# Exponentials, weight splits, a rotation, a cosine product and the split of k at other places in slots 2 to 6 of a linear-attention layer

## The chip, the cores and the metric

The kernel runs on one core of one Trainium2 chip. The metric is the device time of one execution in microseconds (us), lower is better. The profile shows one execution: its span runs from the first to the last instruction, and the time of the same execution as the metric counts it is a little longer.

## The reference

Causal linear attention with 16 query heads and 4 key/value heads of width 128 over 1024 positions of width 256, then layer norm, a gated feed-forward part with ternary weights, and layer norm again. What the change touches is the attention part:

```python
q = (x @ Wq.T).reshape(bsz, seq_len, H, HD).transpose(0, 2, 1, 3)     # H = 16, HD = 128
k = (x @ Wk.T).reshape(bsz, seq_len, KVH, HD).transpose(0, 2, 1, 3)   # KVH = 4
v = (x @ Wv.T).reshape(bsz, seq_len, KVH, HD).transpose(0, 2, 1, 3)
q = q * cos + _rotate_half(q) * sin
k = k * cos + _rotate_half(k) * sin
qf = jax.nn.elu(q) + 1.0
kf = jax.nn.elu(k) + 1.0
# for every position s, in order:
state = state + k_s[..., :, None] * v_s[..., None, :]
z = z + k_s
num = jnp.einsum('bhe,bhed->bhd', q_s, state)
den = jnp.einsum('bhe,bhe->bh', q_s, z)[..., None] + EPS
# out = num / den, then out @ Wo.T, residual, layer norm, feed-forward part
```

## The kernel before

**Tiling.** The 1024 positions are 4 pairs of two chunks of 128. A pair has 5 units: unit 5*pair is k (4 key heads), units 5*pair+1 to 5*pair+4 are q of the query heads of key head 0 to 3. Attention runs over 32 slots, 8 per pair: slot n is pair n // 8, key head (n % 8) // 2, chunk n % 2.

**Splits.** A float32 matrix that goes through a fast product is split in two parts: ScalarE copies the high part (`split_weight`, `q_high`, `k_high`, `split_attn` there), and VectorE or GpSimd subtracts it for the low part (`q_low`, `k_low`, `split_weight` on GpSimd; `split_weight` for pieces V and 6, and `split_attn`, on VectorE). Weight pieces are K, Q0 to Q3 and V, then 6 to 9, the four quarters of Wo. `HIGH` lists the order in which ScalarE splits them, and `wait_split` turns a piece into a semaphore count by it. Tile names: `w_hi`, `w_lo`, `wo_hi`, `wo_lo` are weights, `q_hi`, `q_lo` a slot's q, `kt_hi`, `kt_lo` a pair's k, `at_hi`, `at_lo` a slot's attention output.

**One unit u on its way.** TensorE projects it (`project`, L407). ScalarE copies its halves crosswise to `by_sin` (`swap_halves`, two instructions at L709). Then VectorE writes `by_cos` (`times_cos`, L981, from PSUM) and GpSimd multiplies `by_sin` by the sine (`times_sin`, L1400), both as soon as the halves are swapped. VectorE adds the two (`rotated`, L988), ScalarE takes the exponential (`exps`, L765), VectorE finishes the feature (`feature`, L999). ScalarE and GpSimd split it per slot (`q_high`, then `q_low` at L1405). The buffers `by_cos`, `by_sin`, `qf` are two deep. `project(u, 0)` waits for `times_cos(u - 1)`, since the PSUM banks are shared.

**One slot n.** TensorE runs `scores(n)` (L479, needs `q_low(n)`), `items(n)` (projections of later units), `out_project(n - 2)` (L532, needs VectorE's `split_attn(n - 2)`), in slots 6 and 7 of a pair a turn of k, `turn_attn(n - 1)` (L517) and `attend(n)` (L498 to L504, needs `mask(n)`). VectorE's slot starts with `split_attn(n - 2)` (L1088), `normalise(n - 1)` (L1072 to L1082) and `mask(n)` (L1066), and then does its steps of the units. ScalarE's slot starts with `split_attn(n - 2)`, GpSimd's with `q_low(n + 1)`. In pair 0 each of the units 5, 6 and 7 is in hand together with the splits of Wo.

**Order.** Each engine runs its instructions in the order in which the function `slot` of its block writes them, and waits on semaphores counted by the other engines. An instruction that waits holds back everything behind it on its engine. Nothing is reordered at run time.

Of the kernel before, what the change touches and what calls it, by code (L numbers as in the profile page):

```python
# [44 lines left out]
def build(nc, x_seq, x_t, wq_t, wk_t, wv_t, wo_t, w1_t, w3_t, w2_t, tables, out):  # L45
    with ExitStack() as ctx:
# [213 lines left out]
        def unit(pair, r):  # L260
            return UNITS * pair + r
# [2 lines left out]
        K, Q0, Q1, Q2, V, Q3 = range(6)  # L264
        PIECES = [wk_t] + [wq_t[:, g * GW:(g + 1) * GW] for g in range(3)] + [wv_t, wq_t[:, 3 * GW:]]
        SLOT = {K: 0, Q0: 1, V: 2, Q1: 3, Q2: 4, Q3: 5, 6: 6, 7: 3, 8: 4, 9: 5}
        HIGH = [K, Q0, Q1, Q2, Q3, 6, 7, 8, V, 9]
        BY_POOL = [K, Q0, Q1, Q2, Q3, 7, 8, 9]
        BY_DVE = [6, V]
        PIECE_OF_UNIT = [K, Q0, Q1, Q2, Q3]  # L270
# [436 lines left out]
        def _(act):  # L707
# [10 lines left out]
            def split_weight(i):  # L718
                loaded(act, i)
                copy(split_piece(i)[0], raw_piece(i)).then_inc(a_w, 1)  # L720
# [57 lines left out]
            def k_high(pair):  # L778
                act.wait_ge(v_qf, unit(pair, 0) + 1)
                if pair >= 2:  # L780
                    act.wait_ge(p_sc, 8 * (pair - 1))
                copy(kt_hi[pair % 2][:, :, :], kft[:, :, :]).then_inc(a_kh, 1)
# [65 lines left out]
            def slot(n):  # L848
                pair, j = divmod(n, 8)
                nxt = unit(pair + 1, 0)  # L850
                more = pair + 1 < PAIRS
                if n >= 2:
                    split_attn(n - 2)
                if j == 0 and pair:
                    exps(unit(pair, 2))
                if (n == 3) if pair == 0 else (j == 2):
                    exps(unit(pair, 3))
                if j == 4:
                    exps(unit(pair, 4))
                if j == 5 and more:  # L860
                    exps(nxt)
                if j == 6 and more:
                    exps(nxt + 1)
                    k_high(pair + 1)
                if 0 < n < SLOTS - 1:
                    q_high(n + 1)
                if j == 0:
                    swap_halves(unit(pair, 3))
                if j == 0 and pair:
                    copy_v(2 * pair + 1)  # L870
                if n == 2:
                    split_x(1)
                if (n == 2) if pair == 0 else (j == 1):
                    swap_halves(unit(pair, 4))
                if j == 2 and more:
                    copy_v(2 * pair + 2)
                if j == 3 and more:
                    swap_halves(nxt)
                if j == 4 and more:
                    swap_halves(nxt + 1)  # L880
                if j == 6 and more:
                    swap_halves(nxt + 2)
                if n == 1:
                    split_weight(6)
                if n == 2:
                    split_weight(7)
                if n == 3:
                    split_weight(8)
                    split_weight(V)
                if n == 4:  # L890
                    split_weight(9)
                if n == 10:
                    sum_weights()
                if j == 4 and pair == PAIRS - 1:
                    split_x1(pair - 1, at_ps)
                if j == 5 and 0 < pair < PAIRS - 1:
                    split_x1(pair - 1, misc_ps)
                if j in (6, 7) and more:
                    copy_k(2 * pair + j - 4, misc_ps)
                if j == 7 and pair + 2 < PAIRS:  # L900
                    split_x(pair + 2)
                if not more and j >= 2:
                    i = 2 * (j - 2)
                    tanh(i)
                    tanh(i + 1)
                    split_gate(i)
                    split_gate(i + 1)
                if n == 30:
                    normalise(0, 0)
                    normalise(0, 1)  # L910
# [51 lines left out]
        def _(dve):  # L962
# [253 lines left out]
            def slot(n):  # L1216
                pair, j = divmod(n, 8)
                nxt = unit(pair + 1, 0)
                more = pair + 1 < PAIRS
                if n >= 2:  # L1220
                    split_attn(n - 2)
                if n:
# [30 lines left out]
                        rotated(3)  # L1253
                        times_cos(4)
                if j == 3:
                    if pair == 0:
                        feature(3)
                    if pair == 0 or not more:
                        rotated(unit(pair, 4))
                    if more:  # L1260
                        times_cos(nxt)
                    if pair:
                        make_x1(pair - 1)
                    if pair == 1:
                        make_scales()
                if j == 4:
                    feature(unit(pair, 4))
                    if more and pair:
                        rotated(nxt)
                    if more:  # L1270
                        times_cos(nxt + 1)
                    if pair == 0:
                        rotated(nxt)
                if j == 5:
                    if more:
                        feature(nxt)
# [3 lines left out]
                    if 0 < pair < PAIRS - 1:  # L1280
                        split_x1(pair - 1, misc_ps)
                if j == 6:
                    if more:
                        feature(nxt + 1)
                        if pair == 2:
                            ternary(0, raw1)
                        times_cos(nxt + 2)
# [90 lines left out]
        def _(pool):  # L1378
# [50 lines left out]
            def slot(n):  # L1429
                pair, j = divmod(n, 8)  # L1430
                nxt = unit(pair + 1, 0)
                more = pair + 1 < PAIRS
                if j == 3 and pair:
                    power(pair - 1)
                if n + 1 < SLOTS:
                    q_low(n + 1)
                if n == 0:
                    split_weight(Q3)
                if (n == 1) if pair == 0 else (j == 0):
                    times_sin(unit(pair, 3))  # L1440
                if (n == 2) if pair == 0 else (j == 1):
                    times_sin(unit(pair, 4))
                if n == 2:
                    split_weight(7)
                if j == 3 and more:
                    times_sin(nxt)
                if n == 3:
                    split_weight(8)
                if j == 4 and more:
                    times_sin(nxt + 1)  # L1450
                if n == 4:
                    split_weight(9)
                if j == 6 and more:
                    times_sin(nxt + 2)
                if n == 3:
                    wait_split(pool, K)
                    wait_split(pool, Q0)
                    nc.gpsimd.memset(v1_odd[:, :, :, HD:VS], 1.0).then_inc(g_set, 1)
                if j == 6 and more:
                    k_low(pair + 1)  # L1460
                if not more and j >= 2:
                    i = 2 * (j - 2)
                    gate_low(i)
                    gate_low(i + 1)
                if n == 29:
                    power2(0)
# [54 lines left out]
```

## Time and profile before

| | us |
|---|---|
| median of 3 runs | 276.08 |
| range of the 3 runs | 275.77 to 276.47 |
| the profiled execution, as the metric counts it | 276.16 |
| its span in the trace | 274.3 |

In the views of the trace, a row of the timeline gives start, duration, engine, line, operation, tiles (out<-in, buffer numbers left out) and, in brackets, how long the engine was idle before it and what ended that. The next instruction of VectorE, ScalarE or GpSimd may start up to 0.1 us before the end of the one before, which is how the profile draws a full queue. PE is TensorE, DVE is VectorE, ACT is ScalarE, POOL is GpSimd.

### The profile page before, as it was taken

What the parts mean: (1) busy time and instruction counts of PE and PEld (TensorE: products, weight loads), DVE (VectorE), ACT (ScalarE), POOL (GpSimd) and SP (SyncE); (2) the same over time, 40 slices, a digit from 0 to 9 for tenths busy, and PEclk for the clock granted to TensorE, in tenths of its full rate; (3) what the DMA queues carried; (4) which work ended last, traced back from release to release, by engine and by line L of the source; (5) the groups of instructions that cost most, each with busy time, mean ns of one, the idle gap of its engine ahead of it and who ended that gap; (6) DMA issues with size and microseconds to landing.
All of it is one profiled execution on the core that took longest, in us unless ns stands there. A gap on an engine that the chain in (4) does not pass through costs nothing.

```text
span 274.3 us, 5363 instructions
## 1 busy us (share of the span) xinstructions
PE 260.1 (95%) x2040; PEld 247.8 (90%) x2040; DVE 222.6 (81%) x405; ACT 151.6 (55%) x226; POOL 145.6 (53%) x98
## 2 busy tenths in 40 slices
PE   8989799879999999999999999999999999999991
PEld 8958599878899999999999999999999999999980
DVE  2887997699995878988958789899988869547883
ACT  4588855956473765564725355647264453433652
POOL 0688787994844525518445355184654334222652
PEclk9999999999999999999999999999999999999998
DMA  6962350108200010000000000000000000100012
GB/s 224 314 224 101 96 175 1 40 0 270 76 0 2 0 41 1 2 0 2 1 0 2 1 2 0 4 0 2 0 0 2 0 2 0 42 0 2 1 38 76
DMA packets 9032, 11.99 MB, mean 44 GB/s; under 512 B 518, under 2 KB 6448, under 8 KB 9008
## 3 DMA queue, kind: packets, MB, share of 16 engines
q1 hardware_dynamic: 8864, 11.53, 12.9%
q8 instruction: 16, 0.26, 0.4%
q10 hardware_dynamic: 144, 0.13, 0.1%
q14 instruction: 8, 0.07, 0.1%
HBM read 10.61 MB, written 1.05 MB: 43 GB/s over the span
## 4 chain that ended last, share of the span: by engine, by line
PE 78%; DVE 8%; issue 3%; DMA 3%; ACT 3%; POOL 2%; SPq 1%; POOLq 0%; DVEq 0%; ACTq 0%
PE ps L407 18%; PE ps L532 15%; PE ps L498 9%; PE ps L500 9%; PE ps L479 8%; PE ps L568 6%; PE ps L517 5%; DMA raw_ffn<-wq_t 3%; PE ps L437 3%; PE ps L597 2%; PE ps L504 2%; DVE by_cos L988 2%; PE ps L454 1%; ACT by_sin L709 1%; POOL w_lo L1382 1%
## 5 line engine op out<-in xcount | busy, mean ns | idle before, releaser
L1405 POOL TENSOR_TENSOR q_lo<-qf,q_hi 128x512 fp32r<-128x512 f32 x31 | 47.4, 1529 | 35.9 <-ACT q_hi L709 35.9
L1400 POOL TENSOR_TENSOR by_sin<-by_sin,cos_sin 128x1024 f32<-128x1024 f32 x18 | 45.0, 2502 | 33.7 <-ACT by_sin L709 33.7
L709 ACT ACTIVATE by_sin<-ps 64x1024 f32<-64x1024 f32 (+1 forms) x40 | 39.1, 977 | 27.7 <-PE ps L407 27.3
L407 PE MATMUL ps<-xc_lo,w_hi 128*128 128x256 f32 x144 | 41.1, 285 | 2.4 <-POOL w_lo L1382 1.3
L500 PE MATMUL ps<-state,qf 128*128 128x129 f32 x224 | 43.3, 275 | 0.0
L407 PE MATMUL ps<-xc_hi,w_lo 128*128 128x256 f32 x144 | 40.7, 282 | 0.0
L407 PE MATMUL ps<-xc_hi,w_hi 128*128 128x256 f32 x144 | 40.6, 282 | 0.0
L532 PE MATMUL ps<-wo_hi,at_lo 128*128 128x256 f32 x124 | 35.0, 283 | 2.0 <-DVE at_lo L1088 2.0
L981 DVE TENSOR_TENSOR by_cos<-ps,cos_sin 128x1024 f32<-128x1024 f32 x18 | 22.0, 1222 | 16.5 <-ACT by_sin L709 16.5
L1426 POOL TENSOR_TENSOR w_hi<-by_cos,w_hi 114x256 fp32r<-114x256 f32 (+1 forms) x23 | 16.7, 737 | 34.3 <-ACT w_hi L709 34.2
L532 PE MATMUL ps<-wo_lo,at_hi 128*128 128x256 f32 x124 | 34.8, 281 | 0.0
L532 PE MATMUL ps<-wo_hi,at_hi 128*128 128x256 f32 x124 | 34.7, 280 | 0.0
L500 PEld LDWEIGHTS ps<-state,qf 128*128 128x128 f32 x224 | 34.0, 192 | 0.0
L407 PEld LDWEIGHTS ps<-xc_lo,w_hi 128*128 128x128 f32 x144 | 27.4, 190 | 5.5 <-issue 4.7
L988 DVE SCALAR_TENSOR_TENSOR by_cos<-by_cos,by_sin 128x1024 f32<-128x1024 f32 x18 | 30.4, 1686 | 0.0
L407 PEld LDWEIGHTS ps<-xc_hi,w_hi 128*128 128x128 f32 x144 | 27.5, 191 | 0.9
L1088 DVE TENSOR_TENSOR at_lo<-ps,at_hi 128x512 fp32r<-128x512 f32 x31 | 21.2, 683 | 7.9 <-ACT at_hi L709 7.9
L407 PEld LDWEIGHTS ps<-xc_hi,w_lo 128*128 128x128 f32 x144 | 27.5, 191 | 0.0
L765 ACT ACTIVATE qf<-by_cos,neg_one 128x1024 f32<-128x1024 f32 x15 | 17.3, 1151 | 16.9 <-PE ps L504 11.4
L532 PEld LDWEIGHTS ps<-wo_hi,at_lo 128*128 128x128 f32 x124 | 23.6, 191 | 2.5 <-DVE at_lo L1088 2.4
L709 ACT ACTIVATE at_hi<-ps 128x512 fp32r<-128x512 f32 x31 | 18.3, 590 | 13.3 <-PE ps L517 13.2
L498 PE MATMUL ps<-raw,probs 128*128 128x129 f32 x128 | 24.8, 275 | 0.0
(135 smaller groups left out, 687.4 us busy)
## 6 DMA issues: line engine op xcount, KB each, us to landing
raw_ffn<-wo_t SPq DMA_DIRECT2D x4, 512.0 KB, 3.5
raw_ffn<-wq_t SPq DMA_DIRECT2D x3, 512.0 KB, 10.1
raw_ffn<-w_t SPq DMA_DIRECT2D x2, 682.0 KB, 5.0
xt<-x_t SPq DMA_DIRECT2D x4, 256.0 KB, 7.3
cos_sin<-tables SPq DMA_DIRECT2D x4, 256.0 KB, 4.1
x_all<-x_seq SPq DMA_DIRECT2D x1, 1024.0 KB, 6.6
out<-x_all SPq DMA_DIRECT2D x7, 128.0 KB, 1.7
raw_ffn<-w_t SPq DMA_DIRECT2D x1, 570.0 KB
```

Of the source, the lines that this page charges most:

```text
L407: last = nc.tensor.matmul(dst[:, h, :], wp[:, k, h * P:(h + 1) * P], xp[:, k, :], start=(k == 0 and m == 0), stop=(k == KT - 1 and m == 2))
L479: last = nc.tensor.matmul(score_ps, kp, qp, start=(m == 0), stop=(m == 2))
L498: last = nc.tensor.matmul(o, probs[:, h * P:(h + 1) * P], values, start=True, stop=chunk == 0)
L500: last = nc.tensor.matmul(o, qf[(GROUPS * pair + g) % 2][:, h, c * P:(c + 1) * P], state[:, g, 0:VW], start=False, stop=True)
L532: last = nc.tensor.matmul(y_ps[:, c, :], ap[:, h * P:(h + 1) * P], wp[:, hh, :], start=(hh == 0 and m == 0 and c == 0), stop=(hh == HEADS ...
L709: return nc.scalar.activation(out_ap, in_ap, ACT.Copy)
L765: nc.scalar.activation(dst, by_cos[u % 2][:, :, :], ACT.Exp, bias=neg_one[:, :]).then_inc(a_ex, 1)
L981: nc.vector.tensor_tensor(by_cos[u % 2][:, :, :], unit_ps(u), table(pair, 0), ALU.mult).then_inc(v_cos, 1)
L988: nc.vector.scalar_tensor_tensor(by_cos[u % 2][:, :, :].rearrange(flat), by_cos[u % 2][:, :, :].rearrange(flat), 1.0, by_sin[u % 2][:, :, ...
L1088: nc.vector.tensor_tensor(lo, at_ps, hi.bitcast(F32), ALU.subtract).then_inc(v_al, 1)
L1400: nc.gpsimd.tensor_tensor(by_sin[u % 2][:, :, :], by_sin[u % 2][:, :, :], sin, ALU.mult).then_inc(g_sin, 1)
L1405: nc.gpsimd.tensor_tensor(q_lo[n % 2][:, :, :], qf[(GROUPS * pair + g) % 2][:, :, c * P:(c + 1) * P], q_hi[n % 2][:, :, :].bitcast(F32), A ...
```

## The change

It moves instructions in slots 2 to 6. No instruction is added or dropped, and TensorE's order and the DMA queue's are the same.

- ScalarE: the high splits of weight pieces 7 and 8 go ahead of `swap_halves(4)` in slot 2 (before: behind `copy_v(2)` in slot 2, and in slot 3). Piece 9 goes from slot 4 to slot 3, piece V from slot 3 to slot 4 behind `q_high(5)`, and `HIGH` follows. `exps(3)` goes ahead of `split_attn(1)`. `k_high(1)` goes behind `swap_halves(7)`.
- VectorE: `feature(3)` goes ahead of `split_attn(1)` at the start of slot 3. In slot 4 `rotated(5)` goes ahead of `feature(4)` and `times_cos(6)`. In slot 6 `times_cos(7)` goes ahead of `feature(6)`.
- GpSimd: the low split of piece 7 goes ahead of `times_sin(4)` in slot 2.

The table of the order (line 267):

```diff
-        HIGH = [K, Q0, Q1, Q2, Q3, 6, 7, 8, V, 9]
+        HIGH = [K, Q0, Q1, Q2, Q3, 6, 7, 8, 9, V]
```

ScalarE's `slot`:

```diff
+                if n == 3:
+                    exps(3)
                 if n >= 2:
                     split_attn(n - 2)
...
-                if (n == 3) if pair == 0 else (j == 2):
+                if j == 2 and pair:
                     exps(unit(pair, 3))
...
                     exps(nxt + 1)
-                    k_high(pair + 1)
+                    if pair:
+                        k_high(pair + 1)
...
                 if n == 2:
                     split_x(1)
+                    split_weight(7)
+                    split_weight(8)
...
+                if n == 4:
+                    split_weight(V)
                 if j == 4 and more:
                     swap_halves(nxt + 1)
...
-                if n == 2:
-                    split_weight(7)
                 if n == 3:
-                    split_weight(8)
-                    split_weight(V)
-                if n == 4:
                     split_weight(9)
+                if n == 6:
+                    k_high(1)
```

VectorE's `slot`:

```diff
+                if n == 3:
+                    feature(3)
                 if n >= 2:
                     split_attn(n - 2)
...
                 if j == 3:
-                    if pair == 0:
-                        feature(3)
...
                 if j == 4:
+                    if pair == 0:
+                        rotated(nxt)
                     feature(unit(pair, 4))
...
-                    if pair == 0:
-                        rotated(nxt)
...
                 if j == 6:
-                    if more:
+                    if pair == 0:
+                        times_cos(7)
+                        feature(6)
+                    elif more:
                         feature(nxt + 1)
```

GpSimd's `slot`:

```diff
+                if n == 2:
+                    split_weight(7)
                 if (n == 2) if pair == 0 else (j == 1):
                     times_sin(unit(pair, 4))
-                if n == 2:
-                    split_weight(7)
```

Where the instructions stand, in three places. ScalarE, slots 2 and 3, before (`by_sin0` is `swap_halves(4)`, `raw` is `copy_v(2)`, `wo_hi` are pieces 7 and 8, `w_hi` is V, `qf0` is `exps(3)`, `q_hi0` is `q_high(4)`, `by_sin1` is `swap_halves(5)`):

```order
L709 ACTIVATE by_sin0<-ps 64x1024 x2
L709 ACTIVATE raw<-ps 128x4x128
L709 ACTIVATE wo_hi<-raw_ffn 128x1024
L709 ACTIVATE at_hi<-ps 128x512
L765 ACTIVATE qf0<-by_cos1,neg_one 128x1024
L709 ACTIVATE q_hi0<-qf0 128x512
L709 ACTIVATE by_sin1<-ps 64x1024 x2
L709 ACTIVATE wo_hi<-raw_ffn 128x1024
L709 ACTIVATE w_hi<-raw 128x1024
L709 ACTIVATE at_hi<-ps 128x512
```

and now (the one `wo_hi` here is piece 9; 7 and 8 stand ahead of these rows):

```order
L709 ACTIVATE by_sin0<-ps 64x1024 x2
L709 ACTIVATE raw<-ps 128x4x128
L765 ACTIVATE qf0<-by_cos1,neg_one 128x1024
L709 ACTIVATE at_hi<-ps 128x512
L709 ACTIVATE q_hi0<-qf0 128x512
L709 ACTIVATE by_sin1<-ps 64x1024 x2
L709 ACTIVATE wo_hi<-raw_ffn 128x1024
L709 ACTIVATE at_hi<-ps 128x512
```

The exponential stands before the split of the attention output, and two weight splits fewer stand between them and the next ones.

VectorE, slot 4, before (`probs` is `mask(4)`, `qf1` is `feature(4)`, `by_cos0<-ps` is `times_cos(6)`, `by_cos1` is `rotated(5)`, `at_lo` is `split_attn(3)` of slot 5):

```order
L1066 TENSOR_TENSOR probs<-ps,const 128x512
L999 SCALAR_TENSOR_TENSOR qf1<-qf1,by_cos0 128x1024
L981 TENSOR_TENSOR by_cos0<-ps,cos_sin1 128x1024
L988 SCALAR_TENSOR_TENSOR by_cos1<-by_cos1,by_sin1 128x1024
L1088 TENSOR_TENSOR at_lo<-ps,at_hi 128x512
```

and now (the changed file has these lines four further down):

```order
L1070 TENSOR_TENSOR probs<-ps,const 128x512
L992 SCALAR_TENSOR_TENSOR by_cos1<-by_cos1,by_sin1 128x1024
L1003 SCALAR_TENSOR_TENSOR qf1<-qf1,by_cos0 128x1024
L985 TENSOR_TENSOR by_cos0<-ps,cos_sin1 128x1024
L1092 TENSOR_TENSOR at_lo<-ps,at_hi 128x512
```

The rotation of unit 5 went from the third place behind the mask to the first.

VectorE, slot 6, before (`qf0` is `feature(6)`, `by_cos1<-ps` is `times_cos(7)`, `at_lo` is `split_attn(5)` of slot 7):

```order
L1066 TENSOR_TENSOR probs<-ps,const 128x512
L999 SCALAR_TENSOR_TENSOR qf0<-qf0,by_cos0 128x1024
L981 TENSOR_TENSOR by_cos1<-ps,cos_sin1 128x1024
L1088 TENSOR_TENSOR at_lo<-ps,at_hi 128x512
L1072 TENSOR_SCALAR den<-ps 128x4
```

and now:

```order
L1070 TENSOR_TENSOR probs<-ps,const 128x512
L985 TENSOR_TENSOR by_cos1<-ps,cos_sin1 128x1024
L1003 SCALAR_TENSOR_TENSOR qf0<-qf0,by_cos0 128x1024
L1092 TENSOR_TENSOR at_lo<-ps,at_hi 128x512
L1076 TENSOR_SCALAR den<-ps 128x4
```

The product and the feature changed places, both still ahead of the low split of slot 5's attention output.

## Rows read from the trace of the kernel before

**Rows 1.** The page: span, busy time by engine, and PE's busy tenths in 40 slices.

```profile
span 274.3 us, 5363 instructions
...
PE 260.1 (95%) x2040; PEld 247.8 (90%) x2040; DVE 222.6 (81%) x405; ACT 151.6 (55%) x226; POOL 145.6 (53%) x98
...
PE   8989799879999999999999999999999999999991
```

**Rows 2.** Timeline of PE, slots 4 to 8: start, duration, instruction, [idle before it].

```profile
48.16 0.47 PE L479 MATMUL ps<-q_hi,kt_lo 128*128 128x512 f32 x1
...
50.01 0.35 PE L407 MATMUL ps<-xc_lo,w_hi 128*128 128x256 f32 x1 [0.91 <-issue]
...
55.83 0.47 PE L479 MATMUL ps<-q_hi,kt_lo 128*128 128x512 f32 x1
...
56.61 0.35 PE L407 MATMUL ps<-xc_lo,w_hi 128*128 128x256 f32 x1
...
59.81 0.39 PE L532 MATMUL ps<-wo_hi,at_lo 128*128 128x256 f32 x1 [1.55 <-DVE at_lo L1088]
...
63.80 0.47 PE L479 MATMUL ps<-q_hi,kt_lo 128*128 128x512 f32 x1
...
66.57 0.39 PE L532 MATMUL ps<-wo_hi,at_lo 128*128 128x256 f32 x1 [0.41 <-DVE at_lo L1088]
...
69.97 0.48 PE L479 MATMUL ps<-q_hi,kt_lo 128*128 128x512 f32 x1
...
71.16 0.36 PE L407 MATMUL ps<-xc_lo,w_hi 128*128 128x256 f32 x1 [0.24 <-DVE by_cos L981]
...
76.88 0.48 PE L479 MATMUL ps<-q_hi,kt_lo 128*128 128x512 f32 x1
```

**Rows 3.** Timeline of DVE, slots 2 to 7.

```profile
37.74 2.32 DVE L988 SCALAR_TENSOR_TENSOR by_cos<-by_cos,by_sin 128x1024 f32<-128x1024 f32 x1
...
39.99 1.21 DVE L981 TENSOR_TENSOR by_cos<-ps,cos_sin 128x1024 f32<-128x1024 f32 x1
...
45.72 1.21 DVE L988 SCALAR_TENSOR_TENSOR by_cos<-by_cos,by_sin 128x1024 f32<-128x1024 f32 x1
...
56.37 2.79 DVE L988 SCALAR_TENSOR_TENSOR by_cos<-by_cos,by_sin 128x1024 f32<-128x1024 f32 x1
...
62.48 2.29 DVE L988 SCALAR_TENSOR_TENSOR by_cos<-by_cos,by_sin 128x1024 f32<-128x1024 f32 x1
...
65.84 0.68 DVE L1088 TENSOR_TENSOR at_lo<-ps,at_hi 128x512 fp32r<-128x512 f32 x1
...
67.51 0.68 DVE L1066 TENSOR_TENSOR probs<-ps,const 128x512 f32<-128x512 f32 x1
```

**Rows 4.** Timeline of POOL, slots 2 to 7.

```profile
37.19 1.78 POOL L1405 TENSOR_TENSOR q_lo<-qf,q_hi 128x512 fp32r<-128x512 f32 x1
...
48.61 2.38 POOL L1400 TENSOR_TENSOR by_sin<-by_sin,cos_sin 128x1024 f32<-128x1024 f32 x1 [0.55 <-ACT by_sin L709]
...
55.67 2.40 POOL L1400 TENSOR_TENSOR by_sin<-by_sin,cos_sin 128x1024 f32<-128x1024 f32 x1
...
58.03 3.38 POOL L1382 TENSOR_TENSOR wo_lo<-raw_ffn,wo_hi 128x1024 fp32r<-128x1024 f32 x1
...
61.37 2.32 POOL L1405 TENSOR_TENSOR q_lo<-qf,q_hi 128x512 fp32r<-128x512 f32 x1
...
67.51 1.29 POOL L1405 TENSOR_TENSOR q_lo<-qf,q_hi 128x512 fp32r<-128x512 f32 x1 [3.81 <-ACT q_hi L709]
```

**Rows 5.** Timeline of ACT, slots 2 to 6.

```profile
39.88 0.60 ACT L709 ACTIVATE raw<-ps 128x512 f32<-128x512 f32 x1
...
64.81 1.16 ACT L765 ACTIVATE qf<-by_cos,neg_one 128x1024 f32<-128x1024 f32 x1 [2.29 <-DVE by_cos L988]
...
65.87 1.04 ACT L709 ACTIVATE kt_hi<-kft 128x1024 fp32r<-128x1024 f32 x1
...
67.45 2.06 ACT L709 ACTIVATE by_sin<-ps 64x1024 f32<-64x1024 f32 x2
```

## The prediction

> **What bounds the kernel now.** I read the page first, then the timelines of the four engines in slots 2 to 8 beside each other. TensorE is busy for 260.1 of 274.3 us, and in every slice from the tenth (61.7 us) to the last but one it is at 90% or more [rows 1]; its timeline has no stall worth a tenth between the one at 71.16 and the tail of the feed-forward part. So only a stall that TensorE has today can be won, and whatever is won at the start of slot 8 is kept to the end: nothing behind it is moved, and its helpers there wait for TensorE, not the reverse. In slots 4 to 7, the changed stretch, it has four stalls [rows 2]: 0.91 ahead of the projection of unit 6 (50.01), 1.55 and 0.41 ahead of the output projections of slots 3 and 4 (59.81, 66.57), 0.24 ahead of that of unit 8 (71.16). That is 3.1 us. The brackets count from the drawn end of a pipelined product; from start to start, as at the first stall, where scores to projection takes 50.01 - 48.16 = 1.85 instead of 56.61 - 55.83 = 0.78, each is 0.16 longer, so all four hold 3.75. With the tenth or so that scores(6) at 63.80 waits for its `q_low`, the ceiling of any gain is 3.9.
>
> **A resource that no row names.** `rotated` takes 1.21 at 45.72, but 2.32, 2.79 and 2.29 at 37.74, 56.37 and 62.48 [rows 3]. Each long one overlaps a GpSimd instruction, and the ends fit a queue of one: `times_sin(6)` runs from 55.67 to 58.07, `rotated(5)` ends at 59.16, 1.09 later; the low split of piece 9 started at 58.03 and ends at 61.41, 2.25 after that [rows 3, 4]. The same at 38.97, then 40.06, and at 63.69, then 64.77. So VectorE's instructions with two inputs in SBUF (`rotated`, `feature`, its weight split) and all of GpSimd's products exclude each other, by turns: whoever waits goes next. Those that read PSUM (`times_cos`, `mask`, `at_lo`) don't take part; `at_lo` keeps its 0.68 [rows 3].
>
> The Trainium skill has this as a rule: in "SBUF — State Buffer", section "Who interferes with whom", a VectorE instruction with two SBUF inputs and a GpSimd instruction that reads SBUF contend for a shared read port, and the one that issues second fully blocks. The trace agrees with that to 0.1 us. The rule speaks against this change, which brings such instructions of the two engines closer together; without it the sum would be the first rival's.
>
> A turn costs: VectorE 1.09; a long one of GpSimd 2.26 behind a wait, and 2.38 alone less an overlap of 0.04, 2.34, back to back; a short one (128x512) 1.29 alone [rows 4], so 1.24 back to back and, less the same saving of 0.12 to 0.15, 1.14 behind a wait.
>
> **The change, part by part.** Everything up to `rotated(3)`, which ends at 40.06, stays. The splits of pieces 7 and 8 on ScalarE now fill the wait ahead of `swap_halves(4)` and cost nothing there: two copies of 1.04 [rows 5] end near 37, and the swap must wait for a projection that ends about 37.8 anyway; `copy_v(2)` still ends at 40.48 [rows 5]. If that cover were gone they would cost up to 2.1 on ScalarE and be absorbed by the wait for the lock that follows.
>
> *Slot 3.* `exps(3)` starts at 40.4 and ends at 41.5. `feature(3)` is issued then, but GpSimd's low split of piece 7, now at 38.93 instead of `times_sin(4)`, waited for `rotated(3)` and holds the lock until 40.06 + 2.26 = 42.32. `feature(3)` ends at 43.4, `times_sin(4)` at 45.7 (it is moved past that split), `q_low(4)` goes straight on to 46.9 and `rotated(4)` ends at 48.0, where it is 46.93 today (45.72 + 1.21). Should `rotated(4)` slip in ahead, the two swap and the sum of turns is the same. `swap_halves(5)`, freed from `q_high(4)`, starts with the end of its projection, near 44.55, and is done at 46.6.
>
> *Slot 4.* `times_cos(5)` (1.21 [rows 3], from PSUM) ends at 49.15, and the projection of unit 6 starts at 49.35 instead of 50.01 [rows 2]: 0.66 of the first stall goes, 0.4 stays. TensorE reaches scores(5) at 55.2. Meanwhile the lock never rests. From 40.06 its holders are: split 7, `feature(3)`, `times_sin(4)`, `q_low(4)`, `rotated(4)`, `times_sin(5)`, split 8, `rotated(5)`, `q_low(5)`, `feature(4)`, `times_sin(6)`, split 9, `feature(5)`, `q_low(6)`, `rotated(6)`. Each is issued before the one ahead of it is done; for `rotated(5)`, say, `at_lo` starts behind `times_cos(5)` at 49.07, the mask ends 1.67 + 0.6 later (67.51 - 65.84, [rows 3]), so it is issued at 51.35, while split 8 holds the lock to 52.6. The sum of turns: six of VectorE, 6.54; four long ones behind a wait, 9.04; two long ones back to back, 4.68; `q_low(4)` 1.24 and two short ones behind a wait, 2.28. Together 23.8.
>
> *Slot 5.* So `rotated(5)` ends at 53.7, not 59.16: the stall of 1.55 goes. But `feature(4)`, now behind it and behind `q_low(5)`, ends at 55.9, and `times_cos(6)` at 57.1 where it was done by 56.6. A new wait comes in its place: the projection of unit 7 starts at 57.3 instead of 56.61. Behind it the output projection of slot 3 starts at 58.8, not 59.81 [rows 2]: 1.0 ahead of today.
>
> *Slot 6.* The chain of turns decides. `q_low(6)` ends at 62.8 and scores(6) starts at 62.9 instead of 63.80 (TensorE would be ready at 62.7). `rotated(6)` ends at 40.06 + 23.8 = 63.9 instead of 64.77. Behind it stand piece V's split and `at_lo(4)` as today, so the output projection of slot 4 starts at 66.57 - 0.88 = 65.7, with its stall as today, and scores(7) at 69.97 - 0.88 = 69.1.
>
> *Slots 6 and 7.* `exps(6)` starts at 63.9; without `k_high(1)` between (start to start 66.81 - 65.87, about 0.94 of a copy of 1.04), `swap_halves(7)` starts at 67.45 - 0.88 - 0.94 = 65.6 and ends at 67.7 [rows 5]. `times_cos(7)` ends at 68.9, in time for TensorE at 69.9: the stall of 0.24 goes. But `feature(6)`, now behind it, is issued at 68.9, while `times_sin(7)` has the lock from 67.8 to 70.15. It ends at 71.2, `at_lo(5)` at 71.85, and the output projection of slot 5, which TensorE reaches at 71.3, starts at 71.9. Today it starts without a stall at 72.65 (71.16 and 12 products). So 0.2 of the lead is given back, and scores(8) starts at 71.9 + (76.88 - 72.65) + 0.07 for a restart, 76.2: a lead of 0.7. The later split of k costs nothing: `k_low(1)` ends at 73.5 and `q_low(8)` at 75.7, 0.5 ahead of scores(8).
>
> **The sum.** Against the profiled execution, 276.16 with a span of 274.3, it is -0.7, or 275.46; against the median, 276.08, it is 275.4. Rounding in the turns (15 by up to 0.02) and the two places where engines meet give 0.1 to 0.4 either way.
>
> **The rivals.**
> *The lock does not bind as I sum it.* If VectorE's instructions took 1.21 and GpSimd's 2.38 or 1.29 side by side, the same walk finds `times_cos(5)` done at 47.9, `times_cos(6)` at 55.35 and `at_lo(5)` at 68.4, all before TensorE needs them, and scores(8) at 73.1: 3.8 less, 272.3. Against it stand four long `rotated` and `q_low` rows. A part of it, say two or three turns that fall into gaps, would give 274.4. Chance 0.1 for both.
> *No wait in slot 7.* Were `times_sin(7)` late (its swap behind something), `feature(6)` would go first, the wait of 0.6 would not come, and scores(8) would start at 69.1 + 6.5 = 75.6: lead 1.3, 274.8. Against it: both start from the same swap. Chance 0.1.
> *Slower: the chain of turns with no saving at a handover.* If each of the 15 turns costs its time alone (1.21 for VectorE, 2.38 and 1.29 for GpSimd), the chain is 1.65 longer, `rotated(6)` ends at 65.5, and `exps(6)`, the swap, `times_sin(7)`, `feature(6)`, `at_lo(5)` hand all of it on: the output projection of slot 5 starts at 73.5, 0.9 late, 277.0. It decides from the point where `rotated(6)` ends after 64.6, since the new order behind the swap costs the rest. The rows show the saving each time, so chance 0.07.
> *It does nothing that reaches slot 8*: the lead of slot 5 is lost in the tail of the chain, with scores(8) within 0.2 of 76.88. Between 275.9 and 276.3, chance 0.11.
>
> **How the numbers follow.** The forecast, 275.4 (own range 275.0 to 275.9), has 0.62. The range of 8 in 10 takes in the second and the fourth rival and the near part of the others: 274.4 to 276.4. A measurement of this kernel tells about 0.3%, 0.83 us, from no change, and the forecast lies just short of that. Faster by more: the first two rivals, 0.2, and of the forecast's 0.62 the quarter or so in which the lead is above 0.83, 0.17; together 0.37. Slower by more: most of the third rival, 0.06. Within 0.3%: 0.57.
>
> **What would show it.** In the profile after: the lock's holders without a gap from 40 to 64 us, and `rotated(4)` near 48.0, `rotated(5)` near 53.7, `rotated(6)` near 63.9; the projection of unit 7 stalled by 1 us or so, the output projection of slot 3 not at all; scores(6) released by `q_low(6)` near 62.9; `feature(6)` of some 2.4 us and behind it a stall of the output projection of slot 5 that was not there. If `rotated(5)` or `feature(3)` takes 1.2 while GpSimd is busy, the lock is not what I take it for; if scores(8) starts before 75.6, the sum is wrong, and if it starts after 76.9, the slower rival is right.

## The result, and the profile after

| | before | after |
|---|---|---|
| median, us | 276.08 (15 runs, 275.24 to 276.59) | 275.2 (15 runs, 274.96 to 275.84) |
| ratio | | 0.9973, 95% interval 0.9966 to 0.998 |
| the profiled execution | 276.16, span 274.3 | 275.84, span 274.0 |

The change takes 0.88 us off the median, between 0.55 and 0.94 by the interval. The forecast was 275.4 with a range of 275.0 to 275.9, and 275.2 lies in it. The profiled execution after is itself 0.64 above its median, since TensorE waited longer for its first weights there (the products behind the DMA of `wq_t` start at 9.93, and at 9.57 before): it starts scores(1) at 28.03, where before started it at 27.57. Behind that the two differ by what the change does. So below I compare slots by the time from scores(1), and for single rows of after I take off the 0.46.

The page after, which answers to [rows 1]:

```profile
span 274.0 us, 5363 instructions
...
PE 259.5 (95%) x2040; PEld 247.1 (90%) x2040; DVE 225.1 (82%) x405; ACT 151.6 (55%) x226; POOL 148.9 (54%) x98
...
PE   8879799989999999999999999999999999999991
```

TensorE's timeline after, slots 4 to 8, which answers to [rows 2]:

```profile
48.59 0.47 PE L479 MATMUL ps<-q_hi,kt_lo 128*128 128x512 f32 x1
...
49.80 0.36 PE L407 MATMUL ps<-xc_lo,w_hi 128*128 128x256 f32 x1 [0.26 <-issue]
...
55.63 0.47 PE L479 MATMUL ps<-q_hi,kt_lo 128*128 128x512 f32 x1
...
57.86 0.36 PE L407 MATMUL ps<-xc_lo,w_hi 128*128 128x256 f32 x1 [1.29 <-DVE by_cos L985]
...
63.31 0.47 PE L479 MATMUL ps<-q_hi,kt_lo 128*128 128x512 f32 x1
...
66.08 0.39 PE L532 MATMUL ps<-wo_hi,at_lo 128*128 128x256 f32 x1 [0.41 <-DVE at_lo L1092]
...
69.48 0.48 PE L479 MATMUL ps<-q_hi,kt_lo 128*128 128x512 f32 x1
...
72.28 0.39 PE L532 MATMUL ps<-wo_hi,at_lo 128*128 128x256 f32 x1 [0.43 <-DVE at_lo L1092]
...
76.57 0.48 PE L479 MATMUL ps<-q_hi,kt_lo 128*128 128x512 f32 x1
```

Three of the four stalls of before are smaller or gone: ahead of the projection of unit 6 0.26 is left of 0.91, the 1.55 ahead of slot 3's output projection and the 0.24 ahead of the projection of unit 8 are not there. Two are new: 1.29 ahead of the projection of unit 7, and 0.43 ahead of slot 5's output projection. The 0.41 of slot 4 stays to the hundredth. The brackets fall from 3.11 to 2.39.

VectorE after, which answers to [rows 3]. From the top: `rotated(4)`, `rotated(5)`, `feature(4)`, `times_cos(6)`, `rotated(6)`, `feature(6)`, `at_lo(5)`:

```profile
46.25 2.21 DVE L992 SCALAR_TENSOR_TENSOR by_cos<-by_cos,by_sin 128x1024 f32<-128x1024 f32 x1
...
51.78 2.40 DVE L992 SCALAR_TENSOR_TENSOR by_cos<-by_cos,by_sin 128x1024 f32<-128x1024 f32 x1
...
54.10 2.29 DVE L1003 SCALAR_TENSOR_TENSOR qf<-qf,by_cos 128x1024 f32<-128x1024 f32 x1
...
56.49 1.22 DVE L985 TENSOR_TENSOR by_cos<-ps,cos_sin 128x1024 f32<-128x1024 f32 x1
...
62.01 2.29 DVE L992 SCALAR_TENSOR_TENSOR by_cos<-by_cos,by_sin 128x1024 f32<-128x1024 f32 x1
...
69.25 2.38 DVE L1003 SCALAR_TENSOR_TENSOR qf<-qf,by_cos 128x1024 f32<-128x1024 f32 x1
...
71.55 0.68 DVE L1092 TENSOR_TENSOR at_lo<-ps,at_hi 128x512 fp32r<-128x512 f32 x1
```

GpSimd after, which answers to [rows 4]. From the top: `times_sin(5)`, split 8, `q_low(5)`, `times_sin(6)`, split 9, `q_low(6)`, `times_sin(7)`:

```profile
47.32 3.40 POOL L1407 TENSOR_TENSOR by_sin<-by_sin,cos_sin 128x1024 f32<-128x1024 f32 x1
...
50.68 2.41 POOL L1389 TENSOR_TENSOR wo_lo<-raw_ffn,wo_hi 128x1024 fp32r<-128x1024 f32 x1
...
53.11 2.21 POOL L1412 TENSOR_TENSOR q_lo<-qf,q_hi 128x512 fp32r<-128x512 f32 x1
...
55.27 3.36 POOL L1407 TENSOR_TENSOR by_sin<-by_sin,cos_sin 128x1024 f32<-128x1024 f32 x1
...
58.60 2.40 POOL L1389 TENSOR_TENSOR wo_lo<-raw_ffn,wo_hi 128x1024 fp32r<-128x1024 f32 x1
...
60.97 2.24 POOL L1412 TENSOR_TENSOR q_lo<-qf,q_hi 128x512 fp32r<-128x512 f32 x1
...
68.15 2.39 POOL L1407 TENSOR_TENSOR by_sin<-by_sin,cos_sin 128x1024 f32<-128x1024 f32 x1 [0.78 <-ACT by_sin L709]
```

Read the ends against each other. Split 8 ends at 53.09, `rotated(5)` at 54.18, `q_low(5)` at 55.32, `feature(4)` at 56.39, `times_sin(6)` at 58.63: steps of 1.09, 1.14, 1.07 and 2.24. The "lock" here is what the prediction inferred: of VectorE's instructions with two inputs in SBUF and GpSimd's products one runs at a time, and a "turn" is the time for which one of them holds it. From `times_sin(5)` to `rotated(6)` (64.30) there is no gap between the turns. VectorE is busy for 225.1 us by the page, 2.5 more than before, and GpSimd 3.3 more, with the same instructions: that is waiting inside rows, and no view of waits lists it.

Where the lead stands, as the time from the start of scores(1) to that of scores(n), in us:

| slot n | before | after | lead |
|---|---|---|---|
| 4 | 20.59 | 20.56 | 0.03 |
| 5 | 28.26 | 27.60 | 0.66 |
| 6 | 36.23 | 35.28 | 0.95 |
| 7 | 42.40 | 41.45 | 0.95 |
| 8 | 49.31 | 48.54 | 0.77 |
| 16 | 104.36 | 103.59 | 0.77 |
| 31 | 209.73 | 208.96 | 0.77 |

The gain is made in slots 4 and 5, 0.18 is given back in slot 7, and from slot 8 on nothing changes any more.

### The profile page after: what moved, and what is told of

Same layout as the page of the kernel before. It is cut to its first block, busy times and chain, and to the rows that moved or that the text cites. A ratio compares the mean times of both kernels' runs of the same rounds, so it can differ in the third digit from the quotient of the medians.

```text
span 274.0 us, 5363 instructions
## 1 busy us (share of the span) xinstructions
PE 259.5 (95%) x2040; PEld 247.1 (90%) x2040; DVE 225.1 (82%) x405; ACT 151.6 (55%) x226; POOL 148.9 (54%) x98
## 4 chain that ended last, share of the span: by engine, by line
PE 66%; DVE 9%; ACT 2%; issue 2%; POOL 1%; POOLq 0%; ACTq 0%; DVEq 0%
PE ps L532 14%; PE ps L407 12%; PE ps L498 8%; PE ps L500 8%; PE ps L479 6%; PE ps L568 6%; PE ps L517 4%; PE ps L437 3%; PE ps L597 2%; PE ps L504 2%; DVE by_cos L992 2%; DVE qf L1003 2%; DVE by_cos L985 1%; ACT x_all L845 1%; PE ps L454 1%
## 5 line engine op out<-in xcount | busy, mean ns | idle before, releaser
L1407 POOL TENSOR_TENSOR by_sin<-by_sin,cos_sin 128x1024 f32<-128x1024 f32 x18 | 47.9, 2659 | 32.1 <-ACT by_sin L709 32.1
L992 DVE SCALAR_TENSOR_TENSOR by_cos<-by_cos,by_sin 128x1024 f32<-128x1024 f32 x18 | 29.8, 1655 | 0.1
```

The lines of the kernel that those rows point to most:

```text
L992: nc.vector.scalar_tensor_tensor(by_cos[u % 2][:, :, :].rearrange(flat), by_cos[u % 2][:, :, :].rearrange(flat), 1.0, by_sin[u % 2][:, :, ...
L1407: nc.gpsimd.tensor_tensor(by_sin[u % 2][:, :, :], by_sin[u % 2][:, :, :], sin, ALU.mult).then_inc(g_sin, 1)
```

## Experiments

All kernels are held against the kernel before on the same chip. "Lead" is as in the table: how much earlier scores(8) starts, from scores(1), than in the kernel before (49.31). The theories: **L**, the instructions that share the lock set the pace, and an order is worth what it does to their turns; **O**, each move wins or loses what its own stall was worth. Medians of different rows were not all measured at the same time (e1 to e4 together, e5 to e8 together, e9 and e10 together), so small differences are read from the lead, which is of one execution each.

| run | edit | median, us | ratio, 95% interval | lead at scores(8) |
|---|---|---|---|---|
| after | the change | 275.2 | 0.9973, 0.9966 to 0.998 | 0.77 |
| e1 | slot 6 undone | 274.42 | 0.9944, 0.9932 to 0.9956 | 1.48 |
| e2 | slot 4 undone | 275.39 | 0.9975, 0.9965 to 0.9985 | 0.70 |
| e3 | splits 8, 9 late | 274.45 | 0.9937, 0.9924 to 0.9949 | 1.93 |
| e4 | slots 2 and 3 alone | 275.17 | 0.9968, 0.9958 to 0.9978 | 0.91 |
| e8 | weight splits alone | 276.01 | 0.9999, 0.999 to 1.0008 | 0.20 |
| e6 | two fills in place of `times_sin(7)` | 274.33 | 0.9936, 0.9923 to 0.995 | 1.46 |
| e7 | e1 and e3 | 273.28 | 0.9906, 0.989 to 0.9921 | 2.60 |
| e5 | e7, split 7 and split V moved | 277.47 | 1.0051, 1.0038 to 1.0063 | -1.28 |
| e9 | e7, split 7 moved | 273.19 | 0.9894, 0.9881 to 0.9906 | 3.11 |
| e10 | e9, slot 4 undone | 274.01 | 0.9925, 0.9912 to 0.9937 | 2.04 |

### e1: slot 6 undone

```diff
                 if j == 6:
-                    if pair == 0:
-                        times_cos(7)
-                        feature(6)
-                    elif more:
+                    if more:
                         feature(nxt + 1)
```

> The changed kernel with slot 6 of VectorE as before: feature(6) ahead of times_cos(7), all else as changed. Theory L (VectorE instructions with two SBUF inputs and GpSimd products take turns, and the turns set the pace): feature(6) is issued behind mask(6), before the swap of unit 7 is done, finds GpSimd idle, takes 1.2 us instead of 2.4, and the output projection of slot 5 no longer stalls; times_cos(7) ends some 0.6 later and is still in time. 0.4 to 0.6 us less than the changed kernel, 274.7. Theory O (the order of VectorE's steps wins what it wins by itself, the lock is a side effect): times_cos(7) later brings the old stall of 0.24 ahead of the projection of unit 8 back, 275.4.

274.42. In the changed kernel this part alone costs 0.7 us. VectorE's `feature(6)` of this run:

```profile
66.84 1.22 DVE L1003 SCALAR_TENSOR_TENSOR qf<-qf,by_cos 128x1024 f32<-128x1024 f32 x1
```

and GpSimd's `times_sin(7)`:

```profile
67.38 2.96 POOL L1404 TENSOR_TENSOR by_sin<-by_sin,cos_sin 128x1024 f32<-128x1024 f32 x1 [0.79 <-ACT by_sin L709]
```

Now the feature is first at the lock and takes 1.22 instead of 2.38, and the product waits, 2.96 instead of 2.39, which holds up nobody. TensorE has no stall left in slot 7. The gain is a little above what I expected because a slot of this kind lasts 6.43 without a stall (68.69 to 75.12) and not the 6.5 that I took.

### e2: slot 4 undone

```diff
                 if j == 4:
-                    if pair == 0:
-                        rotated(nxt)
                     feature(unit(pair, 4))
...
                     if more:
                         times_cos(nxt + 1)
+                    if pair == 0:
+                        rotated(nxt)
```

> The changed kernel with slot 4 of VectorE as before: feature(4), times_cos(6), rotated(5). Theory L: the chain of turns has the same members and ends at the same time. times_cos(6) is done near 55.8, so the projection of unit 7 doesn't stall, but at_lo(3) comes behind rotated(5), which waits for times_sin(6), and the output projection of slot 3 starts near 58.85, as it does in the changed kernel; rotated(6) ends at the same 63.8. Within 0.2 us of the changed kernel, 275.2. Theory O: the rotation put first is what removed the stall of 1.55 ahead of the output projection of slot 3; undone, it costs 1.0 or more, 276.2.

275.39, lead 0.70 against 0.77: the rotation's move, on its face the one that removes the largest stall, is worth 0.07 here. TensorE's output projection of slot 3 stalls again, and the projection of unit 7 no longer does:

```profile
55.30 0.47 PE L479 MATMUL ps<-q_hi,kt_lo 128*128 128x512 f32 x1
...
59.09 0.38 PE L532 MATMUL ps<-wo_hi,at_lo 128*128 128x256 f32 x1 [1.35 <-DVE at_lo L1092]
...
63.07 0.47 PE L479 MATMUL ps<-q_hi,kt_lo 128*128 128x512 f32 x1
```

Scores(6) starts at 63.07, 35.33 behind scores(1), against 35.28 in the changed kernel. The chain of turns has the same members, so it ends at the same time, whichever instruction of it TensorE happens to be waiting for.

### e4 and e8: slots 2 and 3 alone, and their weight splits alone

e4 takes back slots 4 and 6 (the edits of e1 and e2) and, on ScalarE, `k_high(1)`:

```diff
-                    if pair:
-                        k_high(pair + 1)
+                    k_high(pair + 1)
...
-                if n == 6:
-                    k_high(1)
```

> The kernel before with the part in slots 2 and 3 alone (weight splits on ScalarE and GpSimd, exps(3) and feature(3) ahead of the split of slot 1's output); VectorE's slots 4 and 6 and k_high(1) as before. Theory L: the same chain of turns, so the lead of 0.9 at rotated(6) is there without the rotation's move; in slot 6 the swap of unit 7 comes behind k_high(1), which costs a stall of 0.2 ahead of the projection of unit 8, and the stall of slot 5's output projection doesn't come. A lead of 1.0 over before, 275.0. Theory O: the moves in slots 4 and 6 made the gain, so 276.0, no gain over before.

275.17, lead 0.91, no less than the whole change. e8 takes back `exps(3)` on ScalarE and `feature(3)` on VectorE too:

```diff
-                if n == 3:
-                    exps(3)
...
-                if j == 2 and pair:
+                if (n == 3) if pair == 0 else (j == 2):
                     exps(unit(pair, 3))
...
-                if n == 3:
-                    feature(3)
...
                 if j == 3:
+                    if pair == 0:
+                        feature(3)
```

> The kernel before with only the weight splits moved (7, 8, 9 and V on ScalarE, 7 on GpSimd, HIGH); exps(3) and feature(3) behind slot 1's split as before. Theory L: feature(3) is issued at 43.4, but times_sin(4), now behind piece 7's split, holds the lock to 44.7, so feature(3) ends near 45.75 as before, q_high(4) and swap_halves(5) behind it stay at 45.8 and 46.4, and the projection of unit 6 starts at 49.9 as before. No gain over before, 276.0: the moved exponential and feature are what the gain of slots 2 and 3 hangs on. Theory W (ScalarE was full, and its splits out of the way make the gain): 275.2, as with slots 2 and 3 together.

276.01, ratio 0.9999: no gain. The lead of 0.20 in its trace is within the interval of the ratio, 0.25 us either way. ScalarE's `q_high(4)` and `swap_halves(5)` of e8:

```profile
45.93 0.63 ACT L709 ACTIVATE q_hi<-qf 128x512 fp32r<-128x512 f32 x1 [3.79 <-DVE qf L998]
...
46.59 2.05 ACT L709 ACTIVATE by_sin<-ps 64x1024 f32<-64x1024 f32 x2
```

The swap starts at 46.59, which is 46.46 on before's clock (scores(1) at 27.70 and 27.57), and 46.49 there, although both weight splits are out of ScalarE's way: it stands behind `q_high(4)`, which waits for `feature(3)`. With the feature ahead of slot 1's split the swap starts at 45.01 in the changed kernel (44.55 on before's clock). Theory W falls: the weight splits alone don't make the gain. Adding the exponential and the feature to them makes 0.71 of the 0.91. Whether these two would make it without the splits moved is not shown, since they were not run alone.

### e3: splits of pieces 8 and 9 late

```diff
-                if n == 3:
-                    split_weight(8)
                 if j == 4 and more:
                     times_sin(nxt + 1)
                 if n == 4:
-                    split_weight(9)
+                    split_weight(8)
+                if n == 7:
+                    split_weight(9)
```

> The changed kernel with GpSimd's low splits of pieces 8 and 9 later in its order: 8 behind times_sin(6) (before: behind times_sin(5)), 9 behind q_low(8) (before: behind times_sin(6)). No instruction less. Theory L: two turns of 2.3 leave the saturated stretch. rotated(5) ends near 52.6 instead of 53.7 and feature(4) near 53.7 instead of 55.9, the projection of unit 7 doesn't stall, scores(6) starts near 61.6 instead of 62.8, rotated(6) ends near 62.6; the stall of 0.4 ahead of the output projection of slot 4 (behind piece V's split) and the one of slot 5 stay. scores(8) starts 1.1 to 1.2 earlier than in the changed kernel, 274.1. Theory O: VectorE's order is unchanged, so nothing moves, 275.2.

274.45, lead 1.93. That is 1.16 more than the changed kernel by slot 8, as expected; by the medians it is 0.75, each of them uncertain by some 0.3, and 274.45 is 0.35 above the 274.1 that I expected. Nothing is left out and VectorE's program is the same, so theory O has no room for this. `rotated(5)` and `feature(4)` of this run:

```profile
51.58 1.31 DVE L992 SCALAR_TENSOR_TENSOR by_cos<-by_cos,by_sin 128x1024 f32<-128x1024 f32 x1
...
52.82 1.21 DVE L1003 SCALAR_TENSOR_TENSOR qf<-qf,by_cos 128x1024 f32<-128x1024 f32 x1
```

They took 2.40 and 2.29; now 1.31 and 1.21.

### e6: a product replaced by fills that only write

This kernel leaves out the sine part of unit 7. It serves to time `feature(6)` and is no version to use.

```diff
+        scratch = sb("scratch", [P, 512])
...
             def times_sin(u):
...
+                if u == 7:
+                    nc.gpsimd.memset(scratch[:, :], 0.0)
+                    nc.gpsimd.memset(by_sin[1][:, :, :], 0.0).then_inc(g_sin, 1)
+                    return
```

> The changed kernel in which GpSimd's times_sin(7) is left out and two fills stand in its place (128x512 of a scratch tile, then 128x1024 of by_sin), which write SBUF and read none of it; unit 7 is computed without its sine part. GpSimd is busy during feature(6) as before. Theory L: feature(6) takes 1.2 us instead of 2.4, at_lo(5) comes 1.1 earlier and the stall of 0.43 ahead of slot 5's output projection goes; 0.5 to 0.7 less than the changed kernel, 274.6. Rival P (VectorE is slowed by whatever GpSimd does at the time, reads or writes): feature(6) keeps some 2.4 and the stall stays, 275.2. If the fills are shorter than the 1.1 us after which feature(6) is issued, the run tells nothing apart.

274.33. GpSimd's fills and the split of k behind them:

```profile
67.23 0.53 POOL L1409 MEMSET scratch<- 128x512 f32 x1 [0.76 <-ACT by_sin L710]
...
67.69 0.95 POOL L1410 MEMSET by_sin<- 128x1024 f32 x1
...
68.61 3.22 POOL L1422 TENSOR_TENSOR kt_lo<-kft,kt_hi 128x1024 fp32r<-128x1024 f32 x1
```

and VectorE's `feature(6)`:

```profile
68.34 1.22 DVE L1004 SCALAR_TENSOR_TENSOR qf<-qf,by_cos 128x1024 f32<-128x1024 f32 x1
```

The feature starts 0.30 before the fill is over, and takes 1.22 all the same; had it waited for the fill, it would show about 1.4 (the 0.30 and a turn of 1.09). The product that does read, `kt_lo` at 68.61, is issued while the feature runs and shows 3.22 instead of 2.40. That is what the Trainium skill says in "SBUF — State Buffer", section "Who interferes with whom": a VectorE instruction with two SBUF inputs contends with a GpSimd instruction that reads SBUF, not with one that only writes it. With an overlap of 0.30 the run speaks for it thinly; the fills were shorter than I wanted.

### e7: both gains together

> Both moves together that gained apart: feature(6) ahead of times_cos(7), and GpSimd's low splits of pieces 8 and 9 behind times_sin(6) and q_low(8). Theory L: scores(7) starts where it does with the late splits, feature(6) takes 1.2, the stall of slot 5's output projection goes as well, and scores(8) starts 2.6 earlier than before; q_low(8) is just in time. 273.6. If the two gains were the same one, 274.4 as either alone.

273.28, ratio 0.9906. The lead of 2.60 is close to the sum of what each added to the changed kernel (0.71 and 1.16 on 0.77, 2.64). The two are separate: one is a wait behind `times_sin(7)`, the other the length of the chain of turns.

### e5: a guess that failed

Against e7, piece V's split on VectorE goes behind mask(6), and GpSimd's split of piece 7 behind `times_sin(4)`:

```diff
                 if j == 5:
-                    if pair == 0:
-                        split_weight(V)
...
                 if j == 6:
+                    if pair == 0:
+                        split_weight(V)
...
-                if n == 2:
-                    split_weight(7)
                 if (n == 2) if pair == 0 else (j == 1):
                     times_sin(unit(pair, 4))
+                if n == 2:
+                    split_weight(7)
```

> The changed kernel with four of its choices turned round: feature(6) ahead of times_cos(7) as in the run with slot 6 undone, GpSimd's splits of pieces 8 and 9 late as in the run with those, piece 7's low split behind times_sin(4) again, and VectorE's low split of piece V behind mask(6) instead of behind rotated(6), so that it isn't ahead of slot 4's at_lo. Theory L: the stall of 0.4 ahead of slot 4's output projection goes, one of 0.3 ahead of the projection of unit 8 comes (times_cos(7) behind piece V's split), and scores(8) starts 2.8 earlier than before: 273.3. If rotated(4) gets its turn ahead of q_low(4), 0.3 less still. Theory O has no reason for a gain from GpSimd's order: 274.4, as with slot 6 undone.

277.47, slower than the kernel before. Up to scores(7) it was ahead as expected, 39.14 behind scores(1) against 42.40 before. Then, on VectorE (piece V's split, `feature(6)`):

```profile
64.61 1.96 DVE L975 TENSOR_TENSOR w_lo<-raw,w_hi 128x1024 fp32r<-128x1024 f32 x1
...
66.49 3.40 DVE L1003 SCALAR_TENSOR_TENSOR qf<-qf,by_cos 128x1024 f32<-128x1024 f32 x1
```

and on GpSimd (`q_low(7)`, `times_sin(7)`):

```profile
64.20 1.29 POOL L1409 TENSOR_TENSOR q_lo<-qf,q_hi 128x512 fp32r<-128x512 f32 x1 [2.86 <-ACT q_hi L709]
...
66.28 2.53 POOL L1404 TENSOR_TENSOR by_sin<-by_sin,cos_sin 128x1024 f32<-128x1024 f32 x1 [0.79 <-ACT by_sin L709]
```

I had taken 1.2 for piece V's split. It met `q_low(7)` at the lock and ended at 66.57, `times_sin(7)`, issued at 66.28, took the next turn, and `feature(6)`, issued 0.21 later than that, waited out the whole product: 3.40. Behind it `times_cos(7)`, and behind that TensorE:

```profile
66.96 0.47 PE L479 MATMUL ps<-q_hi,kt_lo 128*128 128x512 f32 x1
...
71.17 0.35 PE L407 MATMUL ps<-xc_lo,w_hi 128*128 128x256 f32 x1 [3.27 <-DVE by_cos L985]
...
72.24 0.42 PE L407 MATMUL ps<-xc_hi,w_lo 128*128 128x256 f32 x1
...
72.46 0.42 PE L407 MATMUL ps<-xc_lo,w_hi 128*128 128x256 f32 x1
...
78.41 0.48 PE L479 MATMUL ps<-q_hi,kt_lo 128*128 128x512 f32 x1
```

TensorE stood still for 3.27 us, and that was not all. Up to 72.07 its products start 0.12 apart, then 0.21 apart to 75.4. The busy time by stretch (busy (instructions) for PE, PEld, DVE, ACT and POOL, then the granted clock):

```profile
68.00:71.00 3.00, 0.00 (x0) 0.00 (x0) 3.00 (x3) 0.88 (x2) 3.00 (x2) 1.00 0.00 0
71.00:72.00 1.00, 0.83 (x7) 0.86 (x8) 0.97 (x5) 0.00 (x0) 1.00 (x1) 1.00 0.00 0
72.00:75.40 3.40, 3.40 (x18) 3.40 (x18) 2.43 (x3) 0.00 (x0) 3.40 (x3) 0.52 0.02 5
75.40:78.40 3.00, 3.00 (x29) 3.00 (x28) 1.01 (x2) 1.60 (x3) 1.26 (x1) 0.98 0.20 26
```

The granted clock over 72.0 to 75.4 is 0.52, the lower of its two levels, 1.2 GHz. It was 1.00 in the stall and up to 72.0, and is 0.98 from 75.4 on. From 71.17 to scores(8) at 78.41 it is 7.24 instead of the 5.72 between the same two points before (71.16 to 76.88 [rows 2]): the stall of 3.27 cost another 1.52 in clock.

### e9 and e10: split 7 moved alone, and the rotation again

e9 is e7 with e5's GpSimd edit only, e10 is e9 with e2's edit.

> The run with slot 6 undone and the late splits of 8 and 9, and in addition GpSimd's low split of piece 7 behind times_sin(4), as in the kernel before. Piece V's split stays where it is. Theory L: as the miss of the run with four choices turned round showed up to its slot 6, rotated(4) gets its turn ahead of q_low(4), takes 1.2, the rest of the stall ahead of the projection of unit 6 goes, and scores(6) starts 0.5 earlier than without it; slots 6 and 7 stay as they are without a wait behind times_sin(7). Lead over before at scores(8) 3.1, 272.9. Rival: what made that run slow was piece 7's place and not piece V's split behind mask(6); then this one is slow as well, over 276.

> The same, with VectorE's slot 4 as in the kernel before: feature(4), times_cos(6), rotated(5). In the changed kernel that order cost 0.1 to 0.2, since the turns were full either way. Theory L: here the turns have gaps, so the order counts: rotated(5) is issued behind times_cos(6), waits for times_sin(6), ends near 57.8 instead of 53, at_lo(3) near 58.5, and the output projection of slot 3, which TensorE reaches at 57.1, stalls by 1.3. 1.0 to 1.4 slower than the other run of this pair, 274.1. If the rotation's place is worth as little as in the changed kernel, 273.0.

e9: 273.19, ratio 0.9894, the lowest of all, 1.1% under the kernel before. It differs from e5 in nothing but the place of piece V's split, so that is what made e5 slow. `rotated(4)` in e9:

```profile
45.67 1.22 DVE L992 SCALAR_TENSOR_TENSOR by_cos<-by_cos,by_sin 128x1024 f32<-128x1024 f32 x1
```

1.22 where the changed kernel has 2.21: it comes ahead of `q_low(4)` now, and TensorE has no stall in slot 4. The traces put e9 0.51 ahead of e7 at scores(8), the medians only 0.09 and the ratios 0.33. With intervals of 0.3 to 0.4 us on each side, what this move gains stays open, and so does whether e9 is faster than e7 at all.

e10: 274.01, 0.82 slower than e9 by the medians, 1.07 by slot 8. The stall of slot 3's output projection is back:

```profile
54.60 0.47 PE L479 MATMUL ps<-q_hi,kt_lo 128*128 128x512 f32 x1
...
58.18 0.38 PE L532 MATMUL ps<-wo_hi,at_lo 128*128 128x256 f32 x1 [1.14 <-DVE at_lo L1092]
...
62.16 0.47 PE L479 MATMUL ps<-q_hi,kt_lo 128*128 128x512 f32 x1
```

So the rotation's place was worth 0.07 in the changed kernel (e2) and is worth about 1 in e9, where splits 8 and 9 have left the chain and split 7 stands behind `times_sin(4)`. Which of these moves makes the difference was not run apart. All but 0.03 of the 1.07 is there at scores(6), 33.62 and 34.66 behind scores(1), so slot 6's order has no part in it.

## Why the prediction was right

The time, -0.7 forecast and -0.88 measured, and the way there:

- **The lock and its turns.** The chain from `rotated(3)` to `rotated(6)` was forecast to end at 63.9 and ends at 63.84 (64.30 less 0.46), with `rotated(4)` at 48.00 (48.0), `rotated(5)` at 53.72 (53.7) and `feature(4)` at 55.93 (55.9) on the way. e3 shows that the chain sets the pace: take two turns out and the lead grows by 1.16. The first rival, in which the two engines work side by side, would have had these rows at 1.2 each. They are 2.21 to 2.40.
- **A row cited wrongly.** That instructions which read PSUM take no turn was read from `at_lo` at 65.84. GpSimd is idle there, from 63.69 to 67.51, so the row doesn't bear on it. Others do: `mask(6)` and `q_low(7)` both start at 67.51 and take 0.68 and 1.29 [rows 3, 4], as they do alone, and in the profile after `times_cos(6)` takes 1.22 from 56.49 while `times_sin(6)` runs to 58.63. The reading holds.
- **The first stall.** The projection of unit 6 starts at 49.34 (forecast 49.35).
- **A new wait for the old one.** The output projection of slot 3 does not stall, the projection of unit 7 does, 1.29 by its bracket. It starts at 57.40, forecast 57.3. This term was 0.1 short: `times_cos(6)` waits by semaphore for the `feature(4)` right ahead of it on its own engine, and starts 0.10 behind its end, where `feature(4)` itself, without such a wait, starts 0.08 before the end of `rotated(5)`. The sum didn't suffer, since the chain decided at scores(6).
- **The chain decides in slot 6.** Scores(6) starts 0.10 behind `q_low(6)`, at 62.85 (62.9), and slot 4's output projection keeps its 0.41.
- **Given back in slot 7.** `feature(6)` takes 2.38, and slot 5's output projection starts at 71.82 (71.9). Forecast: 0.2 of the lead lost; measured: 0.18. e1 shows what the prediction didn't ask: with the old order the lead would not only have been kept but grown to 1.48, with no stall in slot 7. The "no wait in slot 7" rival came near to that (lead 1.3, 274.8), but tied it to a late swap. The old order was enough.
- **The slower rival** was not seen: the handovers from `rotated(5)` to `times_sin(6)` kept their saving of about 0.1 each. Nor was the one in which nothing reaches slot 8: the lead there is 0.77.

What the prediction did not say is which part of the change the gain hangs on. It told the stalls one by one, and a reader could have credited the rotation with the 1.55. The runs put it elsewhere: `exps(3)` and `feature(3)` ahead of slot 1's split add 0.71 to what the weight splits make (e4 less e8), the rotation 0.07 (e2), and slot 6's order costs 0.71 (e1). The later `k_high(1)` was not run alone. e1 less e4 leaves 0.57 for it and the rotation together. 0.12 of that is there at scores(7), and the other 0.45 comes in slot 7, where e4 has a stall of 0.21 ahead of the projection of unit 8 and e1 has none. That points to `k_high(1)`, since the rotation stands in slot 4, but doesn't show it.

The forecast put 0.37 on faster by more than 0.3%, 0.57 on within it. The measured 0.27% lies within, and its interval, 0.20% to 0.34%, reaches over that line.

## What to carry to other kernels

Where two engines take turns at a lock without a gap, a stall on a third may be only where their chain becomes visible. Here, moving the instruction that the stall named moved the stall (e2, 0.07 us), and taking two turns out of the full stretch gained 1.16 us (e3). With fewer turns in the stretch the same move was worth 1.07 us (e10 against e9), so ask first whether the lock is ever free. Look for rows of one shape that are longer than their shortest by the length of a row of the other engine; the views of waits show nothing of it. And when an instruction is moved within such a stretch, ask who is issued first at the lock behind it: in e5 `feature(6)` was issued 0.21 us behind `times_sin(7)`, and its row took 3.40 us instead of 1.22.

## What the runs showed of the hardware

- In the rows read here turns at the lock alternate: whoever waits goes next, also against an engine whose next instruction is ready (`rotated(5)` between split 8 and `q_low(5)`). In no row read here did an engine take two turns while the other waited. A turn behind a wait is 0.1 us shorter than the instruction alone: 1.09 and 1.21 on VectorE, 2.25 and 2.38 on GpSimd.
- In one row, `times_cos(6)` after, a wait by semaphore for the instruction right ahead on VectorE cost 0.18 us between the two (56.39 to 56.49, against the usual overlap of 0.08).
- A standstill of TensorE of 3.27 us, after which it ran at its full level for 0.9 us, was followed by some 3.4 us at a granted clock of 0.52 (e5), worth another 1.52 us. Ahead of the stall the granted clock was 1.00, and it stayed 1.00 through the stall of 1.55 us in the kernel before.
